# Centring on GpSimd alone, squares through PSUM two tiles earlier, and a one-pass router threshold

**Profiler page.** The page is one execution under the profiler, slowest core; times in us unless marked ns, Lnnn a source line. Parts: engine busy times, 40 slices in busy tenths (PEclk is TensorE's granted clock), DMA queues, the critical chain, the costliest instruction groups (busy, mean ns, idle before and its releaser), DMA issues.

```text
span 1749.5 us, 36192 instructions; the slowest of 8 cores (1743.7 to 1749.5 us)
## 1 busy us (share of the span) xinstructions
PE 1647.0 (94%) x11467; PEld 926.5 (53%) x11644; DVE 788.9 (45%) x1999; ACT 965.9 (55%) x1503; POOL 206.3 (12%) x277
## 2 busy tenths in 40 slices
PE   4929987799999999999999999999999999999998
PEld 4716553355555555555555555555555555555555
DVE  3797758625353434342543424343525252524252
ACT  3325611465556666665556666655566666666667
POOL 1358700000000000000010000000000000000000
PEclk9969998999999999999999999999999999999999
DMA  9992051243433333434233343435333434343421
GB/s 148 160 160 50 2 92 35 67 82 79 78 76 81 80 89 81 87 87 90 68 76 82 79 87 77 94 68 95 81 83 89 85 79 87 74 85 77 82 65 52
DMA packets 88886, 143.82 MB, mean 82 GB/s; under 512 B 41584, under 2 KB 41600, under 8 KB 86016
## 3 DMA queue, kind: packets, MB, share of 16 engines
q0 software_dynamic: 13968, 61.50, 22.4%
q1 hardware_dynamic: 74736, 80.01, 16.6%
HBM read 177.79 MB, written 16.79 MB: 111 GB/s over the span
## 4 chain that ended last, share of the span: by engine, by line
PE 85%; DVE 5%; DMA 4%; DVEq 2%; issue 2%; ACT 1%; POOL 0%; ACTq 0%; SPq 0%; POOLq 0%
PE pb L1021 55%; PE pb L1038 13%; PE pb L1054 10%; PE pb L876 3%; DMA xnt<-xt 3%; DVE ar L429 2%; DMA ar<-ssin 1%; PE pb L936 1%; PE pb L1024 1%; DVEq L616 1%; PE pb L911 0%; DVEq L501 0%; ACT ar L831 0%; DVE ar L640 0%; DVE part L643 0%
## 5 line engine op out<-in xcount | busy, mean ns | idle before, releaser
L1021 PE MATMUL pb<-xnt,ar 128*128 128x512 bf16 x4608 | 1173.4, 381 | 8.0
L831 ACT ACTIVATE ar<-pb,cneg 128x512 bf16<-128x512 f32 x1024 | 696.9, 686 | 536.0 <-PE pb L1054 477.4
L1021 PEld LDWEIGHTS pb<-xnt,ar 128*128 128x128 bf16 x4608 | 452.2, 98 | 443.4 <-issue 10.7
L1038 PEld LDWEIGHTS pb<-vt,ar 128*128 128x128 bf16 x4096 | 302.1, 98 | 204.3 <-issue 1.7
L1038 PE MATMUL pb<-vt,ar 128*128 128x129 bf16 x4096 | 378.5, 220 | 1.4 <-ACT ar L831 0.4
L1054 PE MATMUL pb<-ar 128*128 128x512 bf16 x858 | 325.1, 379 | 1.2 <-ACT ar L831 1.2
L692 DVE TENSOR_TENSOR ar<-pb,ar 128x512 f32<-128x512 f32 x144 | 99.1, 688 | 166.0 <-PE pb L1021 86.0
L336 POOL TENSOR_TENSOR root<-bnd,c_half 128x1 f32<-128x1 f32 x64 | 36.5, 570 | 771.6 <-DVE bnd L659 771.6
L698 DVE SCALAR_TENSOR_TENSOR ar<-ar 128x512 bf16<-128x512 f32 x64 | 44.3, 693 | 184.3 <-ACT ar L852 164.2
L593 DVE RECIPROCAL rz<-pb 128x2 f32<-128x2 f32 x128 | 15.1, 160 | 241.3 <-PE pb L1038 238.5
L876 PE MATMUL pb<-ar,xnt 128*128 128x128 bf16 (+3 forms) x832 | 116.6, 301 | 1.1 <-DVE ar L458 0.7
(11 more groups left out here) (116 smaller groups left out, 856.7 us busy)
## 6 DMA issues: line engine op xcount, KB each, us to landing
ar<-rrow SPq DMA_DIRECT2D x144, 256.0 KB, 3.5
ar<-wblk POOLq DMA_DIRECT2D x56, 512.0 KB, 6.6
xnt<-xt POOLq DMA_DIRECT2D x16, 1024.0 KB, 27.8
ar<-xr SPq DMA_DIRECT2D x64, 256.0 KB, 2.9
out<-ar SPq DMA_DIRECT2D x64, 256.0 KB, 2.6
ar<-wblk POOLq DMA_DIRECT2D x16, 544.0 KB, 6.1
ar<-wvp POOLq DMA_DIRECT2D x4, 1024.0 KB, 31.8
ar<-law POOLq DMA_DIRECT2D x1, 1104.0 KB, 28.6
```

What stands on the lines that cost most here:

```text
L831: e.activation(exps[n % 4], bank[n % 3], AF.Exp, bias=cneg[:, u % 8:u % 8 + 1], scale=RSC).then_inc(s_exp, 1)
L1021: mm = e.matmul(ps[:].rearrange("p (t c) -> p t c", c=128), wj, xn4[:, 4 * b:4 * b + 4, j, :], start=j == 0, stop=kind != "G" and j == 31)
L1038: mm = e.matmul(bank[3 + k // 2][:, 256 * (k % 2):256 * (k % 2) + 129], exps[m % 4][:, 128 * k:128 * k + 128], vt4[:, i, u // 16, 0:129], ...
```

**Old kernel.**

| what | value |
|---|---|
| median of 3 runs | 1752.13 us (1750.49 to 1752.32) |
| the profiled execution: its time, its span | 1751.02 us, 1749.5 us |
| TensorE busy in the span | 1647.0 us (94%) |
| VectorE, ScalarE, GpSimd busy | 788.9, 965.9, 206.3 us |
| TensorE busy, 90 to 130 us | 11.00 of 40 us, granted clock 0.62 |
| TensorE busy, 250 to 290 us | 25.82 of 40 us, granted clock 0.79 |
| TensorE busy, 290 to 330 us | 26.54 of 40 us, granted clock 0.87 |
| TensorE busy, 450 to 1749 us | 1284.07 of 1299 us, granted clock 1.00 |
| first projection matmul (L1021) of the 64 steps | 237.20 us |
| step 60 (transposes, L1074) | 327.00 us |
| transfer of the sine table in the chain that ended last | from 231.08 us, 22.51 us |

**Reference program.**

```python
def _layernorm(x, axis=-1, eps=1e-5):
    m = jnp.mean(x, axis=axis, keepdims=True)
    v = jnp.var(x, axis=axis, keepdims=True)
    return (x - m) / jnp.sqrt(v + eps)
...
        def sparsemax(z):
            E = z.shape[-1]
            z_sorted = -jnp.sort(-z, axis=-1)
            z_cum = jnp.cumsum(z_sorted, axis=-1)
            k = jnp.arange(1, E + 1, dtype=z.dtype)
            support = 1.0 + k * z_sorted > z_cum
            k_z = jnp.sum(support, axis=-1, keepdims=True)
            tau_sum = jnp.take_along_axis(z_cum, k_z.astype(jnp.int32) - 1, axis=-1)
            tau = (tau_sum - 1.0) / k_z.astype(z.dtype)
            return jnp.maximum(z - tau, 0.0)
...
        base_out = jnp.einsum('bsd,od->bso', x, W_base) + b_base
        logits = jnp.einsum('bsd,ed->bse', x, W_router) + b_router
        weights = sparsemax(logits)
        h = jnp.einsum('bsd,edr->bser', x, lora_A)
        expert_out = jnp.einsum('bser,bse,ero->bso', h, weights, lora_B)
...
    xn = _layernorm(x, axis=-1)
    s = attention(xn)      # q, k, v projections, rotary embedding, softmax
    g = _silu(ffn(xn))     # the five lines above
    x = x + s * g
```

**Change tried.** GpSimd centres tiles 12 to 15 too, with three of the centrings placed among its loads of the first weights and of the cosine and sine tables. The squares of tiles 4 and 5 are 1024 wide and go partly to PSUM, as those of later tiles did before; all wide tiles are folded once more, to 256 columns, so that the column sum takes two matmuls of four. The eight turns of the threshold's iteration are replaced by the differences of all pairs of experts of a token, from which the support and the threshold follow directly. The norm matmuls of the first eight projections come one step later.

```diff
@@ -86,7 +86,7 @@
 
 
 ROPE_MU, ROPE_EV, ROPE_DO, ROPE_SQ = at_step(ROPES, 1), at_step(ROPES, 2), at_step(ROPES, 3), at_step(ROPES, 6)
-ROPE_PT, ROPE_NM, ROPE_MX = at_step(ROPES, 7), at_step(ROPES, 10, 2), at_step(ROPES, 11, 2)
+ROPE_PT, ROPE_NM, ROPE_MX = at_step(ROPES, 7), at_step(ROPES, 10, 3), at_step(ROPES, 11, 3)
 GATE_U, GATE_T, GATE_Y = at_step(GATES, 1), at_step(GATES, 3), at_step(GATES, 4)
 LAST = PRO + 64 * NH + 10
 
...
@@ -116,8 +116,6 @@
 ROW_AT = {}
 for _f in range(2, len(FILLS)):
     ROW_AT.setdefault(DONE[_f - 2] + 2, []).append(_f)
-CEN_AT = {9: (12, 13), 17: (14, 15)}
-NPC = 12
 
 
 def av_steps(n):
...
@@ -221,7 +218,7 @@
         sq = [f32(50944 + 2048 * i, 512) for i in range(3)]
         parx = f32(59136, 512)
         parw = f32(50944, 1024)
-        acw = [f32(55040, 512), f32(59136, 512)]
+        acw = [f32(55040, 256), f32(56064, 256)]
         psq = [pb[:, 1024:2048], pb[:, 3072:4096]]
 
         def tbank(t):
...
@@ -240,14 +237,13 @@
         def row_of(t):
             return rowf[t] if t < 4 else rowb[t % 2]
 
-        def mean_row(t):
-            return row_of(t)[:, 0:128] if t < NT - 2 else mrow3[:, 128 * (t - 14):128 * (t - 14) + 128]
-
         bvrow = f32(61184, 512)
         csa = f32(63232, 138)
 
         rv, mf = f32(48640, 128), f32(49152, 128)
         tau, sr, cnt, rc = f32(49664, 16), f32(49728, 16), f32(49792, 16), f32(49856, 16)
+        prs = f32(31488, 1024)
+        prs4 = prs.rearrange("p (t j i) -> p t j i", j=8, i=8)
         z3, rv3, mf3 = (a.rearrange("p (t c) -> p t c", c=8) for a in (zl, rv, mf))
 
         sem = lambda n: es.enter_context(nc.semaphore(n))
...
@@ -297,7 +293,7 @@
                 e.wait_ge(s_lg, t + 1)
                 for j in range(4):
                     x3 = xn4[:, t, 8 * j:8 * j + 8, :]
-                    e.tensor_tensor(x3, x3, mean_row(t).unsqueeze(1).to_broadcast([128, 8, 128]),
+                    e.tensor_tensor(x3, x3, row_of(t)[:, 0:128].unsqueeze(1).to_broadcast([128, 8, 128]),
                                     ALU.add).then_inc(s_cp, 1)
 
             for k in range(4):
...
@@ -317,19 +313,22 @@
                 x_load(t)
                 if t >= 9:
                     centre(t - 9)
-            for t in range(NT - 9, NPC):
+            for t in range(NT - 9, NT - 3):
                 centre(t)
 
             e.wait_ge(s_vh, 1)
             e.dma_start(out=wslot[0][:, 0:2048], in_=wblk[0][:, 0:2048]).then_inc(s_w[0], 16)
             e.dma_start(out=wslot[1][:, 0:2048], in_=wblk[0][:, 2048:4096]).then_inc(s_w[1], 16)
             e.dma_start(out=wslot[2][:, 0:2048], in_=wblk[1][:, 0:2048]).then_inc(s_w[2], 16)
+            centre(NT - 3)
             e.wait_ge(s_v, NT)
+            e.dma_start(out=c_cos, in_=cosf).then_inc(s_cs, 16)
             e.dma_start(out=wtmp, in_=wblk[1][:, 2048:4096]).then_inc(s_w[3], 16)
-            e.dma_start(out=c_cos, in_=cosf).then_inc(s_cs, 16)
             e.dma_start(out=c_sin, in_=ssin).then_inc(s_cs, 16)
+            centre(NT - 2)
             e.wait_ge(s_row, NT)
             e.dma_start(out=c_m32[:], in_=m32).then_inc(s_m32, 16)
+            centre(NT - 1)
 
             def bound(u):
                 e.wait_ge(s_bq, u + 1)
...
@@ -436,26 +435,29 @@
 
             def add_first(t):
 
-                e.wait_ge(s_sqx, 48 + 4 * (t - 6) + 2)
+                e.wait_ge(s_sqx, 32 + 4 * (t - 4) + 2)
                 e.drain()
                 e.tensor_tensor(parw, parw, psq[0], ALU.add).then_inc(s_op1, 1)
 
             def add_second(t):
-                e.wait_ge(s_sqx, 48 + 4 * (t - 6) + 3)
+                e.wait_ge(s_sqx, 32 + 4 * (t - 4) + 3)
                 e.drain()
                 e.tensor_tensor(parw, parw, psq[1], ALU.add).then_inc(s_op2, 1)
 
             def add_third(t):
-                e.wait_ge(s_sqx, 48 + 4 * (t - 6) + 4)
+                e.wait_ge(s_sqx, 32 + 4 * (t - 4) + 4)
                 e.drain()
                 e.tensor_tensor(psq[0][:, 0:512], parw[:, 0:512], psq[0][:, 0:512], ALU.add)
                 e.tensor_tensor(parw[:, 512:1024], parw[:, 512:1024], psq[0][:, 512:1024], ALU.add)
 
             def add_fold(t):
                 e.drain()
-                if t >= 8:
+                e.tensor_tensor(psq[0][:, 0:256], parw[:, 512:768], psq[0][:, 0:256], ALU.add)
+                e.tensor_tensor(parw[:, 768:1024], parw[:, 768:1024], psq[0][:, 256:512], ALU.add)
+                e.drain()
+                if t >= 6:
                     e.wait_ge(s_ss, t - 1)
-                e.tensor_tensor(acw[t % 2], parw[:, 512:1024], psq[0][:, 0:512], ALU.add).then_inc(s_acc, 1)
+                e.tensor_tensor(acw[t % 2], parw[:, 768:1024], psq[0][:, 0:256], ALU.add).then_inc(s_acc, 1)
 
             def variance(t):
 
...
@@ -519,10 +521,12 @@
             e.drain()
             token_mean(0)
             token_mean(1)
-            reduce_x(4)
-            token_mean(2)
-            token_mean(3)
-            reduce_x(5)
+            for t in (4, 5):
+                add_first(t)
+                add_second(t)
+                add_third(t)
+                add_fold(t)
+                token_mean(t - 2)
             for t in range(4, NT - 3):
                 variance(t)
                 value_mean(t)
...
@@ -546,33 +550,32 @@
 
             tau_b = tau.unsqueeze(2).to_broadcast([128, 16, 8])
 
-            def sparse_first():
+            def sparse_pairs():
+
                 e.wait_ge(s_cst, 64)
                 e.drain()
                 e.tensor_tensor(z3, z3, rt.unsqueeze(2).to_broadcast([128, 16, 8]), ALU.mult)
                 e.drain()
                 e.tensor_tensor(z3, z3, c_br[:].unsqueeze(1).to_broadcast([128, 16, 8]), ALU.add)
                 e.drain()
-                e.reduce_sum(tau, z3, axis=AX)
-                e.drain()
-                e.tensor_scalar(tau, tau, -1.0, 0.125, ALU.add, ALU.mult)
-
-            def sparse_turn():
-                e.drain()
-                e.tensor_tensor(rv3, z3, tau_b, ALU.subtract)
-                e.drain()
-                e.tensor_scalar(rv, rv, 0.0, None, ALU.max)
-                e.drain()
-                e.tensor_scalar(mf, rv, 1e30, 1.0, ALU.mult, ALU.min)
+                e.tensor_tensor(prs4, z3.unsqueeze(2).to_broadcast([128, 16, 8, 8]),
+                                z3.unsqueeze(3).to_broadcast([128, 16, 8, 8]), ALU.subtract)
+                e.drain()
+                e.tensor_scalar(prs, prs, 0.0, None, ALU.max)
+
+            def sparse_mask():
+                e.drain()
+                e.reduce_sum(rv, prs.rearrange("p (n i) -> p n i", i=8), axis=AX)
+                e.drain()
+                e.tensor_scalar(mf, rv, 1.0, None, ALU.is_lt)
+                e.drain()
+                e.tensor_tensor(rv, zl, mf, ALU.mult)
+                e.reduce_sum(cnt, mf3, axis=AX)
+                e.drain()
                 e.reduce_sum(sr, rv3, axis=AX)
-                e.drain()
-                e.reduce_sum(cnt, mf3, axis=AX)
-                e.drain()
                 e.reciprocal(rc, cnt)
                 e.drain()
-                e.scalar_tensor_tensor(out=sr, in0=sr, scalar=-1.0, in1=rc, op0=ALU.add, op1=ALU.mult)
-                e.drain()
-                e.tensor_tensor(tau, tau, sr, ALU.add)
+                e.scalar_tensor_tensor(out=tau, in0=sr, scalar=-1.0, in1=rc, op0=ALU.add, op1=ALU.mult)
 
             def sparse_end():
                 e.drain()
...
@@ -705,20 +708,16 @@
                 if st == 22:
                     e.wait_ge(s_cst, 64)
                     e.tensor_scalar(c_bh[:], c_bb[:], 0.5, None, ALU.mult).then_inc(s_bh, 1)
-                    sparse_first()
-                if st in range(24, 56, 4):
-                    sparse_turn()
-                if st == 54:
+                if st == 34:
+                    sparse_pairs()
+                if st == 42:
+                    sparse_mask()
+                if st == 50:
                     sparse_end()
                 for r in ROPE_MU.get(st, ()):
                     scale_fill(ROPES[r])
                 for g in GATE_U.get(st, ()):
                     scale_fill(GATES[g])
-                for t in CEN_AT.get(st, ()):
-                    e.wait_ge(s_rwc, t + 1)
-                    x3 = xn4[:, t]
-                    m3 = mean_row(t)
-                    e.tensor_tensor(x3, x3, m3.unsqueeze(1).to_broadcast([128, 32, 128]), ALU.add).then_inc(s_cd, 1)
                 for g in GATE_Y.get(st, ()):
                     gate_y(g)
                 for r in ROPE_DO.get(st, ()):
...
@@ -751,12 +750,12 @@
                         e.wait_ge(s_acc, t)
                     elif j == 1:
                         e.wait_ge(s_csc, 1)
-                    elif j == 2 and t == 6:
+                    elif j == 2 and t == 4:
                         e.wait_ge(s_vadd, 4)
                     elif j == 2:
-                        e.wait_ge(s_op2, t - 6)
+                        e.wait_ge(s_op2, t - 4)
                     else:
```

(48 more changed lines are left out.)

**Outcome.** The kernel now needs 3.2% less time.

The changed kernel takes 1696.34 us (median) against 1751.9 us: the ratio is 0.9679, with a 95% interval of 0.9662 to 0.9695. It is faster by 3.2%; the medians are 55.6 us apart.

What follows compares the result with a forecast made beforehand. TensorE was taken as the bound behind two early idle stretches. Gains of 29 + 5 + 5 + 11 = 50 us, less 3 us for new small waits, gave 1705 us, range 1691 to 1720.

Steps and rivals of the forecast that it cites:

- the first stretch: Idle TensorE time at tile 4: GpSimd's centrings keep a VectorE addition from SBUF for 33.41 us; squares through PSUM end it.
- The wait of the sum matmul: At tile 4, TensorE's sum matmul waits 29.39 us behind the held addition; this goes, minus 29 us.
- Half clock behind the wait: Tiles 4 and 5 ran at half clock after TensorE's idle time, costing some 5 us; minus 5.
- Four passes for eight in a sum matmul: Each sum matmul, 1.02 us, saves 0.5 us for some ten tiles; minus 5 us.
- the longer fold fits into VectorE's slack: In summing the squares, VectorE's extra folding was claimed to fit into its spare time; no cost was booked.
- 3 us for small waits: Taken off the summed gain of 50 us, for new small waits; no place in the kernel was named.
- The second stretch: First eight projections, held up by VectorE: 36 us of its work goes against about 5 us for pairs; minus 11 net.
- nearly unhindered: TensorE after the first norm matmul, itself about 9 us later, was expected to run with almost no waits; minus 11 net.
- two centrings of 8.75 us and eight turns together: Work leaving VectorE in the first eight projections, turns about 2.36 us each: together 36 us, against about 5 us for pairs.
- The cost in the late loads: Cosine, sine and weight-half loads start some 16 us later, first rotations wait for GpSimd; first norm matmul about 9 us later.
- The way to end slower: Late tables and starved rotations cost 25 us each, tile 4 stalls again: about 1770 us; chance of slower 0.02.

**Why the prediction was right, and where a term was off.**

**Main cause of the first stretch: right.** The prediction read one 33 us addition of VectorE as held off SBUF by GpSimd's centrings, and forecast that squares sent through PSUM end it. This is shown from both sides: with the squares of tiles 4 and 5 back in SBUF the changed kernel took 1729.02 us, 32.7 us more, and the addition lasted 32.95 us again; in the kernel before, with nothing changed but a wait that kept GpSimd from centring until these squares were summed, it took 0.69 us, and the sum matmul of tile 4 came at 88.86 us in place of 118.17 us. GpSimd's centrings, which kept VectorE out of SBUF, were the main cause of the lost time, and taking the additions out of their way gave about 33 of the measured 55.6 us. The wait in the second kernel also held back GpSimd's loads. That it is the centrings which hold VectorE, the changed kernel with its last loads issued ahead shows: there a VectorE copy stayed out for 8.4 us in which GpSimd only centred.

**The terms of this stretch.** The wait of the sum matmul was put at 29 us; the sum matmul came 27.6 us earlier. Half clock behind the wait, with the small waits of tiles 4 and 5, was put at 5 us: from the sum matmul of tile 4 to that of tile 6 it was 25.52 us and is 18.96 us, so 6.6 us. Four passes for eight in a sum matmul were put at 5 us; the rest of the stretch, up to the first projection matmul, went from 93.51 to 90.81 us, 2.7 us. Here the claim that the longer fold fits into VectorE's slack failed at the end: the value projection of tile 15 waits 1.86 us for the last fold, where it waited 0.75 us. Sum: 36.9 us, where 39 us less 3 us for small waits had been set. That these agree so well is partly luck: two terms were too large by 1.4 and 2.3 us, one too small by 1.6 us.

**The second stretch, the first eight projections: right in sign, mis-sized, 11 us forecast and 20.2 us measured.** The first norm matmul was expected 9 us later than before, counted from the first projection matmul; it came 7.1 us later (32.7 against 25.6 us). The failed step is the one behind it: from there to the transposes of step 60 it was 64.0 us and is 36.7 us, 27.3 us less, where "nearly unhindered" had been booked as about 20 us. The price of a VectorE hold-up on TensorE is more than the wait: behind waits of 7.41, 4.96 and 3.82 us the next 32 matmuls ran partly at half clock (9.96, 9.32 and 8.54 us in place of 7.07 us), behind those of 1.81 and 2.59 us they did not.

**What won it was not what the sum said.** The prediction booked two centrings of 8.75 us and eight turns together, 36 us taken off VectorE. With the eight turns put back alone, some 14 us more of work for VectorE, the kernel took 1713.29 us, 17 us more, and TensorE's way from the first to the sixth norm matmul was 18.5 us longer. With the centring of tiles 12 to 15 put back on VectorE alone, the cores' spans were 1687.2 to 1691.5 us, the same as or a little below 1690.2 to 1691.8 us. So the turns are nearly all of the 20.2 us. Moving the centring was worth nothing: off VectorE it saved later in the stretch what it cost at its start, in late loads and in a first rotation that had to wait. The later step of the norm matmuls was not run by itself. With the turns back and the other two moves kept, the stretch took 87.9 to 88.0 us, against 88.3 to 89.6 us in the kernel before, so beside the turns the two together are worth under 2 us; what the later step is worth once the turns are gone, no run shows.

**The cost in the late loads: seen, with two parts that do not add.** The prediction had the loads start 16 us later, and the first rotations wait until GpSimd ends. Both came: TensorE waited 9.04 us for the weight half, and the first copy of the rotation took 2.52 us and ended 0.17 us behind the last centring. With the loads issued ahead of the centrings the sine table was there 9 us earlier, and the norm matmul only 1.5 us: the second cause stood right behind the first. The prediction named both operands in SBUF as what makes the rotation wait; the instruction that waited was already the copy in front, which has one input.

**The way to end slower.** It wanted the late tables and held rotations to cost 25 us each and another stall at tile 4. The tables and the hold together put the first norm matmul off by 7.1 us, and no addition over the squares of tile 4 has two SBUF operands any more.

**Which operations are held.** The traces hold the addition with two SBUF operands (33.41 us for 0.69 us) and the copy within SBUF (8.88 us for 0.29 us), and no operation with an operand in PSUM: in the changed kernel 24 additions of 128x1024 stood beside a centring, and each took 1.22 us. The Trainium skill, page "SBUF — State Buffer", section "SBUF: two separate sides", states that GpSimd takes a pair of SBUF ports under an exclusive lock that VectorE needs for operations with two SBUF inputs or in a two-port mode; as to which operations wait, the traces agree. By the same section of the Trainium skill the lock is held for one instruction; here the addition stayed out over some fifteen centring instructions and three load issues between them, so what a held addition costs is a whole row of centrings, and the measurement decides. The Trainium skill's page "VectorE: DVE Perf Modes", section "Mode 2×_2P — use both read ports for one tensor", says that a `tensor_copy` can use both read ports, which agrees with a held copy.

**What to carry to other kernels.**

An operation that lasts many times its usual length in one place is a wait that the profile books as work: compare it with its own mean elsewhere, and look at which other engine stops when it ends. Work moved to an idle engine is not free when it keeps the other one from memory, or when the idle engine also issues the loads: price what it holds up, and let VectorE read one operand from PSUM where GpSimd must run beside it. Where one engine paces another through a short chain, count the small operations in the chain first: here eight turns of 2.4 us cost TensorE 18.5 us, while moving 17.5 us of centring from VectorE to GpSimd won nothing.

**What the runs showed of the hardware.**

- VectorE's held operations ended right behind the last of a row of centrings, in every kernel that had one: the addition 0.56 and 0.57 us behind it (its own length is 0.69 us), the copy 0.16 to 0.17 us behind it at lengths of 2.52, 3.43 and 8.88 us. Between two centrings GpSimd did a load issue of 0.57 us, and the addition ended in none of the three such gaps. With the loads issued ahead, the copy of 0.29 us started in such a gap, 0.31 us before the next centring, and stayed out until that one ended. GpSimd itself was not slowed: 8.4 us for a tile with VectorE waiting or at work.
- A copy of 64x512 bf16 within SBUF, with one input, is held like an addition of two (8.88 us in place of 0.29 us). Small operations of VectorE within SBUF, on one column, were not: beside the centrings they kept their 0.13 to 0.22 us, in five kernels.
